# Token scores right behind the head scores in layer two of a gated two-layer block, with their maximum taken between the head maxima

**Profiler page.** How to read it: one execution, slowest core, us unless ns; L and a number is a source line. 1 busy time by engine, 2 the same in 40 slices (tenths; PEclk the granted TensorE clock), 3 DMA queues, 4 the chain that set the end, 5 groups by cost and what they waited for, 6 DMA issues and landing times.

```text
span 1618.2 us, 52841 instructions
## 1 busy us (share of the span) xinstructions
PE 1499.3 (93%) x17129; PEld 1304.2 (81%) x17130; DVE 1285.3 (79%) x4046; ACT 1103.2 (68%) x2757; POOL 1186.7 (73%) x1715
## 2 busy tenths in 40 slices
PE   6888888866999789999999999999999999999996
PEld 4666666646999479888888888888888889889985
DVE  4777777754555378988999989988998999988885
ACT  4888888843556457677676776677667766776664
POOL 4666666632455568888888888888888888888785
PEclk9999999977999899999999999999999999999998
DMA  3221222225543000000000000000000000000000
GB/s 81 86 65 65 65 65 65 79 83 130 146 137 85 27 15 15 21 15 15 21 20 16 15 21 16 20 15 21 15 22 15 17 19 21 15 15 18 5 7 11
DMA packets 85963, 64.84 MB, mean 40 GB/s; under 512 B 11888, under 2 KB 81552, under 8 KB 85776
## 3 DMA queue, kind: packets, MB, share of 16 engines
q1 hardware_dynamic: 70368, 45.13, 9.6%
q0 software_dynamic: 5120, 12.62, 2.5%
q10 hardware_dynamic: 10288, 4.74, 1.1%
HBM read 35.74 MB, written 22.52 MB: 36 GB/s over the span
## 4 chain that ended last, share of the span: by engine, by line
PE 80%; issue 7%; DVE 6%; POOL 2%; ACT 2%; DMA 1%; SPq 0%; POOLq 0%; DVEq 0%; ACTq 0%
PE s_bank L2016 12%; PE s_bank L2018 11%; PE s_bank L2017 11%; PE tb L1833 7%; PE s_bank L1951 4%; PE po L1963 4%; PE s_bank L1813 4%; PE po L1847 3%; PE m L1784 2%; PE s_bank L2164 2%; PE s_bank L1822 1%; PE m L1863 1%; DVE qkv L1567 1%; PE m L1767 1%; PE s_bank L2151 1%
## 5 line engine op out<-in xcount | busy, mean ns | idle before, releaser
L746 POOL TENSOR_TENSOR qkv<-qkv,scaled 128x384 f32<-128x384 f32 x480 | 489.3, 1019 | 85.3 <-ACT scaled L1032 36.1
L1032 ACT ACTIVATE scaled<-s_bank,wg 128x384 f32<-128x384 f32 x449 | 260.2, 584 | 114.7 <-PE s_bank L2018 110.1
L2016 PE MATMUL s_bank<-proj_hi,hn_hi 128*128 128x384 f32 x900 | 327.3, 364 | 5.4 <-DVE qkv L1567 5.4
L1567 DVE SCALAR_TENSOR_TENSOR qkv<-s_bank,wg,qkv 128x384 f32<-128x384 f32 x449 | 273.7, 610 | 51.0 <-PE s_bank L2018 41.0
L2018 PE MATMUL s_bank<-proj_hi,hn_lo 128*128 128x384 f32 x900 | 302.5, 336 | 0.0
L2017 PE MATMUL s_bank<-proj_lo,hn_hi 128*128 128x384 f32 x900 | 301.6, 335 | 0.0
L900 ACT ACTIVATE pT<-tb 128x512 f32<-128x512 f32 x256 | 154.6, 604 | 111.2 <-PE tb L1833 110.5
L1833 PE MATMUL tb<-ident,prob 128*128 128x128 f32 x1024 | 162.9, 283 | 46.3 <-issue 30.5
L2016 PEld LDWEIGHTS s_bank<-proj_hi,hn_hi 128*128 128x128 f32 x900 | 169.5, 188 | 18.8 <-DVE qkv L1567 14.0
L1833 PEld LDWEIGHTS tb<-ident,prob 128*128 128x128 f32 x1024 | 119.6, 145 | 71.3 <-issue 63.1
L2017 PEld LDWEIGHTS s_bank<-proj_lo,hn_hi 128*128 128x128 f32 x900 | 170.0, 189 | 1.6
(11 more groups left out here) (288 smaller groups left out, 3753.5 us busy)
## 6 DMA issues: line engine op xcount, KB each, us to landing
xs<-sorted_in SPq DMA_DIRECT2D x71, 128.5 KB, 2.1
sorted_out<-yo SPq DMA_DIRECT2D x71, 64.0 KB, 1.6
xin<-in_x SPq DMA_DIRECT2D x32, 128.0 KB, 2.1
cin<-in_ctx SPq DMA_DIRECT2D x32, 128.0 KB, 2.4
ctx_cols<-xcT SPq DMA_DIRECT2D x32, 128.0 KB, 1.8
w<-in_L_ffn_W SPq DMA_DIRECT2D x16, 256.0 KB
xcT<-ctx_cols SPq DMA_DIRECT2D x32, 128.0 KB, 2.8
kx<-kT SPq DMA_DIRECT2D x128, 32.0 KB
```

Of the source, the lines that this page charges most:

```text
L746: g.tensor_tensor(into, into, scaled[m % SCALED][:, 0:cols], ALU.add).then_inc(dense_added, 1)
L1032: ins = act.activation(into, bank[:, 0:3 * D], ACT.Copy, scale=wg[v % 4][:, 1, k:k + 1])
L1567: v.scalar_tensor_tensor(out=acc, in0=bank[:, 0:3 * D], scalar=wg[w % 4][:, 0, k:k + 1], in1=acc, op0=ALU.mult, op1=ALU.add).then_inc(dens ...
L2016: pe.matmul(bank[:, 0:cols], hi[:, tile], of(proj_hi), start=True, stop=False)
```

**Timings so far.**

| | before |
|---|---|
| median of three runs | 1620.34 us |
| profiled execution | 1619.88 us, span 1618.2 us |
| TensorE matmul busy | 1499.3 us, 93% |
| VectorE busy | 1285.3 us, 79% |
| ScalarE busy | 1103.2 us, 68% |
| GpSimd busy | 1186.7 us, 73% |
| TensorE busy from 1000 to 1300 us | 297.71 of 300.00 us |
| mean granted clock there | 1.00 |
| chain that ended last | TensorE 80%, issue 7%, VectorE 6% |

**Task.**

```python
# layer two, feed-forward part (gates: softmax over the experts with a positive logit)
q = moe_proj(q_proj); k = moe_proj(k_proj); v = moe_proj(v_proj)   # sum over e of w[n, e] * (x[n] @ proj[e])
scores = jnp.einsum('bth,bsh->bts', q, k) / sqrt(h)
attn = softmax(scores, axis=-1)
o = jnp.einsum('bts,bsh->bth', attn, v)
z = jnp.einsum('ne,nh->enh', w, o)
out = jnp.einsum('enh,ehc->nc', z, o_proj)
```

**Modification.** On TensorE the token scores of unit u-1 move from behind the second expert product of tile 0 to directly behind the head scores (unit 1 of the pipeline: behind the expert products that follow them). The queries and keys of unit u+3, which overwrite the same bank, now wait until VectorE has finished the token maximum and its subtraction (`s1_ready`) instead of the copy of queries and keys (`qk1_ready`). The wait for the queries' copy (`qk_ready`) moves from the token scores to the token weights. On VectorE the token maximum moves from behind the third accumulation to between the second and third head maximum (for u = 1 to behind the fourth).

```diff
@@ VectorE, body1(u)
                 max_bank(u + 2, 1)
                 if u == 1:
                     token_keys(u - 1)
+                else:
+                    token_max(u - 1)
                 max_bank(u + 2, 2)
                 if u != 0:
                     take(u, "q", 1)
                 max_bank(u + 2, 3)
+                if u == 1:
+                    token_max(u - 1)
                 take(u, "q", 2)
-                token_max(u - 1)
                 take(u, "q", 3, 4)
@@ TensorE, token_scores(v)
-                    since((v + 4, s[1]["qk_ready"], v + 5))
                     pe.wait_ge(f["qk1_ready"], v + 1)
@@ TensorE, token_weights(v)
+                    since((v + 4, s[1]["qk_ready"], v + 5))
                     pe.wait_ge(f["pn_ready"], v + 1)
@@ TensorE, upper_queries_keys(v)
-                    since((v - 4, f["qk1_ready"], v - 3), (v - 2, s[1]["x_mid_ready"], v - 1), (v - 1, s[1]["k_ready"], v),
+                    since((v - 4, f["s1_ready"], v - 3), (v - 2, s[1]["x_mid_ready"], v - 1), (v - 1, s[1]["k_ready"], v),
                           (v, s[1]["k_ready"], v + 1))
@@ TensorE, body1(u)
                 upper_scores(u)
                 if u == 1:
                     token_transposes(u - 1)
+                else:
+                    token_scores(u - 1)
                 if u != 0:
                     tokens_parts(u, 0, 1)
                     tokens_parts(u, 1, 1)
+                if u == 1:
+                    token_scores(u - 1)
                 subtract_bank(u + 2, 0)
                 upper_normed(u + 1)
                 upper_queries_keys(u + 3)
                 subtract_bank(u + 2, 1)
                 subtract_bank(u + 2, 2)
                 tokens_parts(u, 0, 2)
-                token_scores(u - 1)
                 subtract_bank(u + 2, 3)
                 tokens_parts(u, 0, 3)
```

**After the run.** Run time went up by 0.73%.

The changed kernel takes 1633.24 us (median of four runs, 1628.8 to 1635.02) against 1620.57 us before (also four runs): ratio 1.0073, 95% interval 1.0052 to 1.0094, so 0.7% slower. The profiled execution took 1628.8 us, with a span of 1627.1 us; it was the fastest of the four, and what the others spent more isn't seen in it.

What follows compares the result with a forecast made beforehand. It took TensorE's list, busy 297.71 of 300 us, to set the end. Some 3 us from 0.10 a unit, 0.05 a unit for the second exponential and about 1 us for the last units summed to about +5: 1625 us, range 1612 to 1633.

Steps and rivals of the forecast that it cites:

- The new wait of the queries for the token maximum: On TensorE, queries and keys also wait for token maximum and subtraction, landing near 1092.5, 0.65 us later than before.
- the forecast's own terms, 1092.31 and 0.12: Ahead of the queries: token maximum and subtraction end at 1092.31, then TensorE's pipeline restarts cold about 0.12 us later.
- TensorE's net loss: In TensorE's list per steady unit: 0.65 us later queries minus 0.55 returned, +0.10 us, some 3 us over 31 units.
- 0.05 for the second exponential: ScalarE gets its first exponential and queries later, which may delay the second exponential the fourth product needs, 0.05 us a unit.
- delay the next product by 0.36 us, as estimated: Token scores behind the head scores on TensorE cost 0.36 us, less than at the old place, sharing one tile-shape change.
- the 0.55 that taking the scores out was to return: At the token scores' old place on TensorE, removing the sixteen small matmuls returns about 0.55 us a unit.
- GpSimd's slide of about 0.4 us against VectorE's multiply: GpSimd's additions slide about 0.4 us against VectorE, whose 1.65 us token-weight multiply already seems to wait; no price given.
- The last bodies: The last units, without head scores, expose the copy ahead of the token scores, about 1 us in all.

**Why the kernel got slower, and where the prediction held.**

The main cause is not on TensorE, where the change was made. The token scores now stand ahead of the second expert products and of the first subtraction of a maximum. ScalarE's first exponential and, behind it in its list, the scaling of the second product of tile 1 come 0.37 us later in the unit (counted from its head scores); GpSimd, which waits for that scaling, starts its addition, its two gathers and its next addition 0.37, 0.36 and 0.28 us later; VectorE's multiply of the token weights doesn't end before 1.30 us after that addition starts, and TensorE waits for the accumulation behind the multiply. A unit went from 32.63 to 32.92 us. With ScalarE's scaling moved ahead of the exponential, and nothing else touched, the unit of the changed kernel is 32.46 us and the kernel takes 1623.3 us instead of 1633.24 (1.0011 of the kernel before, interval 0.9994 to 1.0029, instead of 1.0073). In the one unit of that kernel where a late gather put the addition back to its place after the change, 9.39 us, the unit took 32.92 us again.

Point by point:

- **Direction.** Slower by about 5 us was forecast (1625, range 1612 to 1633); it is slower by 0.7% or 12.7 us, with a median of 1633.24 just at the upper end of the range. The direction was right, the forecast size was under half of what came. And the direction was partly luck: the loss on TensorE that gave it its sign is there, but costs nothing here, and another chain made the kernel slower.
- **The new wait of the queries for the token maximum** was forecast with its restart as what turns a gain on TensorE into a loss. It is there, 0.23 us, and with the restart the keys' product behind the queries starts 0.64 us later in the unit (3.64 instead of 3.00), where 0.65 was forecast (the forecast's own terms, 1092.31 and 0.12, give 0.60). The mechanism was seen rightly; what it costs the unit was not. With the maximum one place earlier the wait is gone and the kernel still takes 1632.8 us, 32.94 us a unit. With the maximum one place later the wait is 0.8 us and the unit only 33.07. This step failed: it priced TensorE's list as if that alone set the unit.
- **TensorE's net loss** was put at 0.10 us a unit, and 0.05 for the second exponential. The token scores at their new place delay the next product by 0.36 us, as estimated. The trace has 0.23 us of loss at the second pass behind the last subtraction: of the 0.55 that taking the scores out was to return, 0.40 came back, with a wait of 0.24 us for that exponential in between. But this loss falls ahead of a place where TensorE already waited 0.52 us for VectorE, and it was covered there. In one unit of each trace the multiply ended too early to matter, and TensorE reached that place by itself, 10.46 us into the unit before and 10.69 after. With ScalarE's scaling moved, the changed list of TensorE sets the unit by itself in 8 of the 23 units from 727 to 1474 us, at 32.40 or 32.41 us, less than the 32.63 of before: TensorE's order alone would not have made the kernel slower than it was. What the old order would take with the scaling moved too wasn't run; about 0.23 us less, as an estimate from 10.46 and 10.69.
- **GpSimd's slide of about 0.4 us against VectorE's multiply** was named in the prediction, in half a sentence and without a price: the 0.10 and 0.05 us a unit and 1 us for the last units make up its sum. It measured 0.37 us at the first addition and 0.28 at the one that counts, and it is the steady loss: 0.29 us a unit, 8.0 us up to the last head scores. The term that decided stood in the sum at nothing.
- **The last bodies** were put at about 1 us for VectorE's copy of the tokens' queries and keys, which the token scores need and which no head scores hide there. They took 3.56 us more; TensorE waited 4.0 us for that copy in three bodies instead of 0.9 in one. With those bodies in the old order too (and the earlier maximum) the tail is 105.67 us, against 108.71 with the earlier maximum alone. In one other execution with the old tail it was 108.94 with the copy's wait just as short, so the tail has a second source, which wasn't followed. Over the profiled executions it took 105.21 to 108.94 us with the old order of the last bodies (four kernels) and 108.70 to 112.68 with the new one (five).

The measured times follow the longer of two chains. One is TensorE's own list, the other GpSimd's addition plus the multiply. Where the second is the longer one, TensorE loads the next product 0.58 us after the multiply's end and the next head scores follow 21.64 us later, in every kernel traced. The multiply ends 10.41 us into the unit before, 10.69 after, 10.72 with the maximum one place earlier and 10.84 with it one place later; the units are 32.63, 32.92, 32.94 and 33.07 us. So this chain set the unit in all four. Only with the scaling moved does TensorE's list come level with it: 32.46 us in most units, with the multiply's end at 10.24, and 32.40 or 32.41 where it ends at 10.00, too early to matter.

The multiply's wait agrees in part with the Trainium skill, page "SBUF — State Buffer", section "SBUF: two separate sides": a VectorE operation with two SBUF inputs and a GpSimd operation that reads SBUF exclude each other for a whole instruction. That fits the multiply, which takes 0.42 us at its shortest and 1.65 to 1.99 here, and the form with a scalar per row, which waited alike. By the same section of the Trainium skill the one that starts first goes first. On that the trace differs, and it decides: it has the multiply starting 0.35 us ahead of the addition, and 0.69 ahead with the earlier maximum, and it ended 1.30 us after the addition's start all the same. A gather of GpSimd ran at both starts, but a gather alone doesn't hold the multiply: in one unit of the kernel before, a gather began 0.08 us ahead of it and ran on, the addition came only 0.97 us after the multiply's start, and the multiply took 0.42 us. What holds one that starts 0.35 to 0.69 us ahead of the addition is open.

Open too is why the median lies 12.7 us above before when the profiled execution lies 8.9 above: only that one has a trace.

**What to carry to other kernels.**

An engine that is 93% busy needn't be the one that sets the period: look for the last wait of the unit and follow its releaser back over the engines, here from TensorE over VectorE's multiply, GpSimd's addition and gathers to a scaling on ScalarE. A delay put ahead of that chain's first link costs most of its length (here 0.29 us of 0.37), and one on another engine's list, off that chain, may cost nothing, so when work is moved forward on one engine, price what then comes later on all the others, starting with the operation that shares a resource. And check by taking the suspected wait away: if the time doesn't move, another wait has taken its place.

**What the runs showed of the hardware that I had not expected.**

- VectorE's multiply of 128x256 elements in SBUF took 0.42 us at its shortest and 1.65, 1.69 and 1.98 us (medians of three kernels: before, changed, maximum earlier) beside GpSimd's work. The sooner VectorE came, the longer it took; wherever it hadn't finished when GpSimd's addition began, it ended 1.29 to 1.33 us after that beginning, in all the steady units of the kernels that have this multiply.
- Writing it as two operations with a scalar per row doesn't escape: 1.82 us for the pair beside the addition.
- The sixteen token-score matmuls behind the head scores, both with small tiles, put the next product 0.36 us later (1.34 instead of 0.98 us into the unit), against the 0.55 reckoned for their old place. The idle time of 0.38 us on the weight loads ahead of them is no shorter for that: the full-size product that stood there before had 0.39.
